# A selective-scan and mixture-of-experts block on eight cores: who places the seeds of the second half's scans, and one bias product for a first layer in place of two

## The chip, the cores and the metric

The kernel runs on the eight cores of one Trainium2 chip. Each core computes one sequence of the batch, and no core waits for another. The metric is the device time of the slowest core in microseconds, as a median over runs. The engines of a core are TensorE (PE, with its weight loads as PEld), VectorE (DVE), ScalarE (ACT), GpSimd (POOL) and SyncE (SP, which here only issues transfers). Each takes its instructions in program order.

## The reference, cut to what matters

A sequence has 512 steps of 128 channels. The first part is a layer norm and a selective scan with 32 states per channel, the second a layer norm and a mixture of 16 experts (two per token) beside a shared expert.

```python
A = -jnp.exp(jnp.clip(A_log, -5.0, 2.0))
Bm = xs @ B_w.T + B_b
Cm = xs @ C_w.T + C_b
dt = jnp.clip(jax.nn.softplus(xs @ dt_w.T + dt_b), 0.001, 0.2)
def step(state, inp):
    x_t, dt_t, B_t, C_t = inp
    A_bar = jnp.exp(dt_t[:, :, None] * A[None])
    B_bar = dt_t[:, :, None] * B_t[:, None, :]
    state = jnp.clip(state * A_bar + B_bar * x_t[:, :, None], -10.0, 10.0)
    y = jnp.einsum('bn,bdn->bd', C_t, state)
...
h = jax.nn.silu(xf @ W1[e] + b1[e]) * (xf @ W11[e] + b11[e])
y = y + (h @ W2[e] + b2[e]) * gates[:, e, None]
```

## The kernel before

**Tiling.** The time axis is cut into two halves of 256 steps, each half into four chunks of 64 (`KC` = 4, `CHUNK` = 64). The 32 states are cut into five groups of 6, 7, 7, 6 and 6 (`SIZES`). A group of one half is a *step* (ten in all), one chunk of a step is a *unit*: 40 units, numbered 0 to 39, of which 20 to 39 are half 1. In a step the chunk number k runs from 0 to 3. So in half 1 units 20, 24, 28, 32 and 36 have k = 0.

**A unit.** ScalarE writes exponentials of the summed step sizes into two PSUM banks, each value twice (`exp`, line 795, 6 or 7 instructions). VectorE multiplies them with the rows of B (`d`, line 985), then runs one scan with a clip over all states of the unit (`scan`, line 991). The scan's row per state is `SEG` = 129 elements: one *seed* and 64 pairs. The seed of a unit with k > 0 is the last state of the unit before it times a ratio `R` (`seed`, line 975, VectorE). For k = 0 it comes from the saved states of half 0 (`SC`), placed by ScalarE (line 799). VectorE then multiplies the scanned states with the rows of C (`prod`, line 1001), and TensorE sums these products over the states (`ysum`, line 585). GpSimd has prepared the rows of B and C ahead (`ub`, line 451, and `wc`, line 462, which needs the inverses `IV` of ScalarE, `inv`, line 809). The rows of B and C are spread over all partitions by DMA from a small table in HBM, one transfer per step and operand.

**What runs beside it.** In half 1 the experts of half 0's tokens run in the same units, one expert x per unit, x = 0 in unit 24: `h1` and `h11` are the two first layers (lines 612 and 615, TensorE), `act1` the tanh (line 864, ScalarE), `q` and `hid` the two products that give the hidden layer (lines 1072 and 1086, VectorE), `gate` the gate (line 530, GpSimd) and `second` the second layer (line 642, TensorE). Unit u works on `hid(x)`, `h11(x+1)`, `second(x)`, `q(x+2)`, `gate(x+2)`, `h1(x+4)` and `act1(x+4)`. After half 1 come the end of the attention part of half 1 and its experts, mostly TensorE.

**The order.** `schedule()` writes one list of items by hand. Each engine walks through the list and issues what is its own, so the order of two items of the same engine is the order in the list. In a unit of half 1 this gives on VectorE: hid, seed, prod (of the unit before), d, q, scan. On TensorE: h11, ysum, second, h1. On ScalarE: the exponentials of the next unit, now and then a conversion of weights (`hi`, line 831, four in half 1), the tanh, and one or two inverses (none in the last step). `exp` of unit u waits for `prod` of unit u-2, since there are two pairs of PSUM banks; `h11(x+1)` waits for `hid(x)`; `act1` waits for its `h1`; `d` waits for the exponentials of its unit.

Of the kernel before, what the change touches and what calls it, by code (L numbers as in the profile page):

```python
# [6 lines left out]
F32 = mybir.dt.float32  # L7
# [41 lines left out]
SEG = 2 * CHUNK + 1  # L49
# [25 lines left out]

def schedule():
# [16 lines left out]
    def unit(u, beside=(), experts=None, late=(), before_d=(), last=False):  # L93
# [13 lines left out]
        if u > 1:  # L107
            out += [("prod", 0 if u == 2 else u - 1), ("wc", u)]
# [11 lines left out]
        if x is not None:  # L120
            out += q(x + 2) * (x + 2 < NE) + h1(x + 4) * (x + 4 < NE)
# [72 lines left out]
def build(nc, x, consts, wmod, wexp, b2, out):  # L194
    items = schedule()
    with ExitStack() as ctx:
# [40 lines left out]
        DT, C0, CC, U = sb("DT", T), sb("C0", T), sb("CC", T), sb("U", T)  # L237
        kap = sb("kap", NB * KC)
        bcb = sb("bcb", 1)
        BC = sb("BC", T, F32, 2 * N)  # L240
# [3 lines left out]
        DD = [sb(f"DD{i}", GM * SEG) for i in range(2)]  # L244
# [10 lines left out]
        acc = sb("acc", TB)  # L255
        S = [sb(f"S{i}", MH * TB) for i in range(SRING)]
        HID = [sb(f"HID{i}", MH * TB) for i in range(2)]
        fy = sb("fy", TB)
# [3 lines left out]
        with ExitStack() as ring:  # L262
            def rows_of(name, count):
                return [ring.enter_context(nc.sbuf_tensor(f"{name}{i}", [P, GM * TB], F32)) for i in range(count)]

            Bt, Ct, IV = rows_of("Bt", BRING), rows_of("Ct", CRING), rows_of("IV", IRING)
# [38 lines left out]
        BCD = nc.dram_tensor("bc_rows", (NB * 2 * N, TB), F32).ap()  # L305
        GD = nc.dram_tensor("gate_rows", (E, TB), F32).ap()

        names = """g_first clipped c0_ready saved seed_ready shift_ready experts_set ld_x ld_ct ld_id ld_c1 ld_c2 ld_m1 ld_m2 dve_own act_own mexp_set d_set xc_set var_ready rstd_ready
# [19 lines left out]

        def tiles(ap, w=D):
            return ap.rearrange("p (j d) -> p j d", d=w)  # L330
# [11 lines left out]
        def segs(t, n):  # L342
            return t[:, 0:n * SEG].rearrange("p (n e) -> p n e", e=SEG)

        def chunk(t, n, k):

            return t[:, 0:n * TB].rearrange("p (n t) -> p n t", t=TB)[:, :, k * CHUNK:(k + 1) * CHUNK]
# [14 lines left out]
        def _(sp):  # L362
# [10 lines left out]
            def rows(step, row0, tile):  # L373
# [4 lines left out]
                return sp.dma_start(tile[:, 0:n * TB], src.unsqueeze(0).broadcast_to([P, n * TB]))  # L378

            def store_rows(b):  # L380
                sp.wait_ge(s("bc_ready"), b + 1)
                sp.dma_start(BCD[b * 2 * N:(b + 1) * 2 * N, :], blk(BC, b)).then_inc(bc_stored[b], 16)
# [34 lines left out]
        def _(pool):  # L417
# [9 lines left out]
            for t in DD:  # L427
                gp.memset(segs(t, GM)[:, :, 0:1], HUGE).then_inc(s("d_set"), 1)
# [15 lines left out]
            for what, i in items:  # L444
                if what == "ub" and i:
# [7 lines left out]
                    if i == 14:  # L453
                        own.wait()
                        gp.tensor_tensor(tiles(XG[:, :]), tiles(X[:, :]), gbias[:, :].unsqueeze(1).broadcast_to([P, TT, D]),
                                         ALU.add).then_inc(s("xg_done"), 1)
                elif what == "wc":
# [4 lines left out]
                    gp.tensor_tensor(r, r, chunk(IV[step % IRING], n, k), ALU.mult).then_inc(s("wc_done"), 1)  # L462
# [751 lines left out]
```

## Time and profile before

| what | us |
|---|---|
| median of three runs | 242.93 |
| range of these runs | 242.58 to 243.04 |
| the profiled execution's own time | 245.28 |
| its span (slowest core, 6) | 243.5 |
| spans of the eight cores in it | 238.1 to 243.5 |
| busy in it: PE, DVE, ACT, POOL | 182.9, 194.4, 154.4, 139.6 |

The times in the rows below are from that one execution, on core 6. It took 2.35 us longer than the median of the runs, and its cores differ by 5 us, so a sum made from its rows is a difference to be put on top of either number. A row's second number is the duration of the instructions on it. Neighbours on one engine overlap by some tens of nanoseconds in these records, so periods are best read from start to start.

### The profile page before, as it was taken

How to read it: one execution, taken by the hardware profiler on the slowest of the kernel's cores; microseconds unless marked ns; L12 is line 12 of the kernel's file. 1: busy time of each engine (PE TensorE's matmuls, PEld its weight loads, DVE VectorE, ACT ScalarE, POOL GpSimd, SP SyncE). 2: the span in 40 equal slices, each digit the busy share in tenths (PEclk: the TensorE clock that was granted, in tenths of full speed). 3: DMA queues.
4: the chain of work that ended last, by engine and by line, in shares of the span. 5: the costliest groups of instructions: out<-in, count | busy, mean ns of one | idle time of the engine just before them, and what ended most of it. 6: DMA issues, size and time to landing. Idle time of an engine off the chain costs nothing.

```text
span 243.5 us, 3865 instructions; the slowest of 8 cores (238.1 to 243.5 us)
## 1 busy us (share of the span) xinstructions
PE 182.9 (75%) x1130; PEld 163.5 (67%) x1130; DVE 194.4 (80%) x371; ACT 154.4 (63%) x437; POOL 139.6 (57%) x154
## 2 busy tenths in 40 slices
PE   0785042553361699788999999999788699999993
PEld 0544042553251697677988788888687599999993
DVE  2468599999999998777999999999968357566665
ACT  2377899988786868465779786787609722423340
POOL 4200776889996933631977597969862014545500
PEclk9999659555578555979999999999999859999999
DMA  6308997699999999704243802620000000000000
GB/s 157 88 11 171 209 265 230 73 252 311 278 286 239 284 308 289 242 0 90 73 122 24 280 26 34 161 46 22 0 3 1 0 0 24 0 0 3 3 3 22
DMA packets 11205, 28.18 MB, mean 116 GB/s; under 512 B 3344, under 2 KB 5808, under 8 KB 11184
## 3 DMA queue, kind: packets, MB, share of 16 engines
q1 hardware_dynamic: 10576, 26.92, 41.8%
q10 hardware_dynamic: 608, 1.01, 1.8%
q8 instruction: 9, 0.15, 0.3%
q14 instruction: 12, 0.10, 0.2%
HBM read 27.52 MB, written 0.41 MB: 115 GB/s over the span
## 4 chain that ended last, share of the span: by engine, by line
PE 29%; POOL 20%; DVE 16%; issue 16%; DMA 11%; ACT 5%; SPq 0%; POOLq 0%; DVEq 0%; ACTq 0%
DMA Ct<-bc_rows 7%; POOL Ct L462 6%; POOL Bt L451 6%; DVE e L991 6%; PE y_sum L585 5%; PE e L642 3%; PE f L609 3%; PE y_sum L642 3%; PE f L604 3%; ACT W1H L831 3%; PE f L605 3%; POOL S L530 3%; PE f L615 2%; DMA GR<-gate_rows 2%; DMA X<-in_x 2%
## 5 line engine op out<-in xcount | busy, mean ns | idle before, releaser
L585 PE MATMUL y_sum<-Ct,y_order 128*128 128x128 f32 (+1 forms) x280 | 50.3, 343 | 39.4 <-DVE Ct L1001 39.4
L585 PEld LDWEIGHTS y_sum<-Ct,y_order 128*128 128x128 f32 x280 | 47.5, 252 | 43.2 <-DVE Ct L1001 30.5
L795 ACT ACTIVATE e<-CC,absA 128x128 f32<-128x128 f32 x217 | 65.6, 354 | 9.8 <-DVE Ct L1001 8.0
L991 DVE TENSOR_TENSOR_SCAN e<-DD,e 128x774 f32<-128x774 f32 (+1 forms) x34 | 63.6, 1870 | 0.3
L462 POOL TENSOR_TENSOR Ct<-Ct,IV 128x384 f32<-128x384 f32 (+1 forms) x40 | 42.1, 1054 | 17.8 <-ACT IV L809 16.3
L451 POOL TENSOR_TENSOR Bt<-Bt,U 128x384 f32<-128x384 f32 (+1 forms) x39 | 41.4, 1064 | 15.2 <-DMA Bt<-bc_rows 15.2
L615 PE MATMUL f<-h2T,WE 128*128 128x256 f32 x144 | 37.9, 386 | 0.0
L520 POOL TENSOR_TENSOR W1L<-WE,W1H 128x512 fp32r<-128x512 f32 x16 | 20.5, 1283 | 26.4 <-DVE HID L1091 19.8
L867 ACT ACTIVATE S<-f,WE 128x256 f32<-128x256 f32 x36 | 15.1, 470 | 29.4 <-PE f L609 29.4
L809 ACT ACTIVATE IV<-CC,negA 128x256 f32<-128x256 f32 x64 | 28.9, 496 | 0.5 <-ACT gT L849 0.5
L642 PE MATMUL y_sum<-WE,HID 128*128 128x128 f32 x208 | 27.9, 277 | 0.7 <-DVE HID L1086 0.5
L642 PEld LDWEIGHTS y_sum<-WE,HID 128*128 128x128 f32 x208 | 25.4, 192 | 1.6 <-DVE HID L1086 0.9
L615 PEld LDWEIGHTS f<-h2T,WE 128*128 128x128 f32 x144 | 25.1, 194 | 2.1
L1001 DVE TENSOR_TENSOR Ct<-e,Ct 128x384 f32<-128x384 f32 (+1 forms) x34 | 19.8, 582 | 5.2 <-POOL Ct L462 2.4
L530 POOL TENSOR_TENSOR S<-S,GR 128x512 f32<-128x512 f32 x16 | 20.3, 1272 | 6.0 <-DMA GR<-gate_rows 4.1
L864 ACT ACTIVATE S<-f 128x512 f32<-128x512 f32 x18 | 10.7, 597 | 17.2 <-PE f L615 16.1
L612 PE MATMUL f<-bsel,brows 100*128 100x256 f32 x72 | 17.8, 330 | 4.1 <-DVE HID L1086 2.8
L985 DVE TENSOR_TENSOR DD<-e,Bt 128x384 f32<-128x384 f32 (+1 forms) x33 | 19.0, 576 | 1.7 <-ACT f L795 1.7
L612 PEld LDWEIGHTS f<-bsel,brows 100*128 100x128 f32 x72 | 11.4, 194 | 9.3 <-DVE HID L1086 7.3
L604 PE MATMUL f<-h2H,W1H 128*128 128x256 f32 x54 | 15.9, 314 | 1.7 <-ACT h2H L825 1.7
L605 PE MATMUL f<-h2H,W1L 128*128 128x256 f32 x54 | 15.0, 297 | 0.0
L831 ACT CAST W1H<-WE 128x512 fp32r<-128x512 f32 x18 | 9.8, 611 | 6.8 <-PE y_sum L585 6.8
(209 smaller groups left out, 304.3 us busy)
## 6 DMA issues: line engine op xcount, KB each, us to landing
WE<-in_wexp SPq DMA_DIRECT2D x18, 386.0 KB, 15.1
Bt<-bc_rows SPq DMA_DIRECT2D x6, 768.0 KB, 8.1
Ct<-bc_rows SPq DMA_DIRECT2D x6, 768.0 KB, 11.9
Bt<-bc_rows SPq DMA_DIRECT2D x4, 896.0 KB, 14.1
Ct<-bc_rows SPq DMA_DIRECT2D x4, 896.0 KB, 14.8
GR<-gate_rows SPq DMA_DIRECT2D x12, 128.0 KB, 3.5
GR<-gate_rows ACTq DMA_DIRECT2D x1, 512.0 KB, 4.7
cs<-in_consts SPq DMA_DIRECT2D x1, 336.0 KB, 3.9
```

The lines of the kernel that those rows point to most:

```text
L451: gp.tensor_tensor(r, r, u.unsqueeze(1).broadcast_to([P, n, CHUNK]), ALU.mult).then_inc(s("ub_done"), 1)
L462: gp.tensor_tensor(r, r, chunk(IV[step % IRING], n, k), ALU.mult).then_inc(s("wc_done"), 1)
L530: gp.tensor_tensor(t, t, gate_tile(n).unsqueeze(1).broadcast_to([P, MH, TB]), ALU.mult).then_inc(s("sg_ready"), 1)
L585: last = mm(YSA[:, cols], y_order[:, :], Ct[step % CRING][:, j * TB + cols.start:j * TB + cols.stop], start=first and j == 0, stop=False, ...
L604: mm(to[m], W1H[e][:, part[m]], h2H[:, :], start=m == 0, stop=False, skip_group_check=True)
L605: mm(to[m], W1L[e][:, part[m]], h2H[:, :], start=False, stop=False, skip_group_check=True)
L612: mm(to[m], brows[1 if c0 else 0][0:KB, :], bsel[0:KB, e * MH + m:e * MH + m + 1].broadcast_to([KB, TB]), start=m == 0, stop=False, skip_g ...
L615: last = mm(to[m], W[e][:, part[m]], h2T[b][:, :], start=False, stop=m == MH - 1, skip_group_check=True)
L642: last = mm(to[:, j * D:(j + 1) * D], HID[x % 2][:, m * TB + j * P:m * TB + (j + 1) * P], W[e][:, 2 * H + m * D:2 * H + (m + 1) * D], star ...
L795: last = A(eb(i)[:, j * SEG + 1:(j + 1) * SEG].rearrange("p (t w) -> p t w", w=2), c, ACT.Exp, scale=absA[:, n0 + j:n0 + j + 1])
L809: A(IV[step % IRING][:, j * TB:(j + 1) * TB], blk(CC, b), ACT.Exp, scale=negA[:, FIRST[g] + j:FIRST[g] + j + 1]).then_inc(s("inv_done"), 1)
L991: own(V.tensor_tensor_scan(e, DD[i % 2][:, 0:n * SEG], e, 0.0, ALU.subtract, ALU.min))
```

## The change

**Seeds.** In units with k > 0 of steps 6 to 9 (`by_act(u)`: units 25 to 27, 29 to 31, 33 to 35 and 37 to 39, twelve in all) VectorE no longer computes the seed. Each chunk of the tables of B, C, C0, CC and DT gets one more column (`CW` = 65, `TW` = 260 for a half). GpSimd copies the ratios into that column of the C rows once per step (line 503). The scan's row in half 1 grows from 129 to 131 elements, so that its last element is the last state in the right scale, and `prod` in these units is 65 wide: its 65th column is the seed of the next unit. ScalarE copies it into the PSUM bank (line 846). The two tiles `DD` are cleared again at the change of halves (`d_again`, GpSimd), and the tables' rows in HBM are 260 instead of 256 numbers long.

**Order.** In these units `prod` of the unit before moves ahead of `hid`; the seed's copy on ScalarE stands behind it and ahead of the next exponentials. The items of the experts ahead (`q`, `gate`, `h1`, `act1`) move behind the inverses.

**Bias.** The two bias products of a first layer (256 columns each) become one of 512 columns.

The pieces of the diff are, in this order: the rule and the order of a unit (`schedule`), the ratios (GpSimd, at `wc` of a step's first chunk), the bias (TensorE, `first_layer`), the seed's copy (ScalarE), and `d` and `prod` (VectorE). Left out are the views of the wider tables and the new memsets at the start.

```diff
+def by_act(u):
+    return u % KC > 0 and u >= HALF + KC
...
         else:
+            if by_act(u):
+                out += [("prod", u - 1), ("seed", u)]
             if x is not None:
                 out += [("hid", x)] + [("h11", x + 1)] * (x + 1 < NE)
-            out += [("seed", u)]
+            if not by_act(u):
+                out += [("seed", u)]
...
-            out += [("prod", 0 if u == 2 else u - 1), ("wc", u)]
+            out += [("prod", 0 if u == 2 else u - 1)] * (not by_act(u)) + [("wc", u)]
+            out += [("d_again", u - HALF + 1)] * (HALF - 1 <= u <= HALF)
...
-        if x is not None:
-            out += q(x + 2) * (x + 2 < NE) + h1(x + 4) * (x + 4 < NE)
+        experts_ahead = [] if x is None else q(x + 2) * (x + 2 < NE) + h1(x + 4) * (x + 4 < NE)
+        if not by_act(u):
+            out += experts_ahead
...
+        if by_act(u):
+            out += experts_ahead
         out += [("scan", u)]
...
+                    if k == 0 and by_act(i + 1):
+                        pool.wait_ge(s("r_ready"), b + 1)
+                        gp.tensor_copy(Ct[step % CRING][:, 0:n * TW].rearrange("p (n k t) -> p n k t", k=KC, t=CW)[:, :, 0:KC - 1, CHUNK],
+                                       R[b][:, :].rearrange("p (k n) -> p k n", n=N)[:, n0:n0 + n, 1:KC]).then_inc(s("ratio_in"), 1)
...
-                for m in range(MH):
-                    mm(to[m], brows[1 if c0 else 0][0:KB, :], bsel[0:KB, e * MH + m:e * MH + m + 1].broadcast_to([KB, TB]),
-                       start=m == 0, stop=False, skip_group_check=True)
+                mm(dst.rearrange("p (m t) -> p m t", m=MH), brows[1 if c0 else 0][0:KB, :],
+                   bsel[0:KB, e * MH:(e + 1) * MH].unsqueeze(2).broadcast_to([KB, MH, TB]), start=True, stop=False, skip_group_check=True)
...
+                elif what == "seed" and by_act(i):
+                    step, k, b, n0, n = where(i)
+                    act.wait_ge(s("prod_done"), i)
+                    nc.scalar.copy(segs(eb(i), n, b)[:, :, 0], chunk(Ct[step % CRING], n, k - 1, CW)[:, :, CHUNK]).then_inc(s("seeded"), 1)
...
+                    if by_act(i):
+                        dve.wait_ge(s("seeded"), sum(by_act(v) for v in range(i + 1)))
...
-                    r = chunk(Ct[step % CRING], n, k)
-                    V.tensor_tensor(r, segs(eb(i), n)[:, :, 2:SEG:2], r, ALU.mult).then_inc(s("prod_done"), 1)
+                    w = CW if i + 1 < NU and by_act(i + 1) else CHUNK
+                    if w == CW:
+                        dve.wait_ge(s("ratio_in"), sum(by_act(j * KC + 1) for j in range(step + 1)))
+                    r = chunk(Ct[step % CRING], n, k, w)
+                    V.tensor_tensor(r, segs(eb(i), n, b)[:, :, 2:2 * w + 1:2], r, ALU.mult).then_inc(s("prod_done"), 1)
```

ScalarE before, from the exponentials for unit 25 to the inverses of unit 26 (`e_0`, `e_1` are the PSUM pairs, `S` the tanh's result, `IV` the inverses):

```order
L795 ACTIVATE e_1<-CC,absA 128x128 x6
L864 ACTIVATE S0<-f0 128x512 [waits h1_ps,hid_done]
L809 ACTIVATE IV1<-CC,negA 128x256 [waits c_ready,wc_done] x2
L795 ACTIVATE e_0<-CC,absA 128x128 [waits c_ready,prod_done]
L795 ACTIVATE e_0<-CC,absA 128x128 x6
L864 ACTIVATE S1<-f12 128x512 [waits h1_ps,hid_done]
L809 ACTIVATE IV1<-CC,negA 128x256 [waits c_ready,wc_done] x2
```

ScalarE now, the same stretch and up to unit 27's seed (`L846` is the seed's copy out of the products in `Ct`):

```order
L837 ACTIVATE e_1<-CC,absA 128x130 x6
L910 ACTIVATE S0<-f0 128x512 [waits h1_ps,hid_done]
L855 ACTIVATE IV1<-CC,negA 128x256 [waits c_ready,wc_done] x2
L846 COPY e_1<-Ct0 128x7 [waits prod_done]
L837 ACTIVATE e_0<-CC,absA 128x130 [waits c_ready,prod_done]
L837 ACTIVATE e_0<-CC,absA 128x130 x6
L855 ACTIVATE IV1<-CC,negA 128x256 [waits c_ready,wc_done] x2
L910 ACTIVATE S1<-f12 128x512 [waits h1_ps,hid_done]
L846 COPY e_0<-Ct0 128x7 [waits prod_done]
```

Three copies per step are new. The copy for unit 25 (k = 1) stands behind the tanh and both inverses of unit 24; the copy for unit 26 directly behind the tanh of unit 25, whose inverses have moved ahead of it.

VectorE before, from hid of unit 25 to hid of unit 26:

```order
L1086 SCALAR_TENSOR_TENSOR HID1<-f12,S1 128x512 [waits q_done,h11_ps]
L975 TENSOR_TENSOR e_1<-e_0,R1 128x7 [waits dve_own,exp_done]
L1001 TENSOR_TENSOR Ct0<-e_0,Ct0 128x7x64 [waits dve_own,wc_done]
L985 TENSOR_TENSOR DD1<-e_1,Bt0 128x7x64 [waits ub_done,exp_done]
L1072 SCALAR_TENSOR_TENSOR S3<-S3,f12 128x512 [waits a1_ready]
L991 SCALAR_TENSOR_TENSOR e_1<-DD1,e_1 128x903 [waits d_done,dve_own]
L1086 SCALAR_TENSOR_TENSOR HID0<-f12,S2 128x512 [waits sg_ready,h11_ps,second_done]
```

VectorE now, from the scan of unit 24 to hid of unit 26:

```order
L1041 SCALAR_TENSOR_TENSOR e_0<-DD0,e_0 128x917 [waits d_done,dve_own]
L1054 TENSOR_TENSOR Ct0<-e_0,Ct0 128x7x65 [waits ratio_in,dve_own,wc_done]
L1139 SCALAR_TENSOR_TENSOR HID1<-f12,S1 128x512 [waits q_done,h11_ps]
L1035 TENSOR_TENSOR DD1<-e_1,Bt0 128x7x64 [waits seeded,ub_done,exp_done]
L1125 SCALAR_TENSOR_TENSOR S3<-S3,f12 128x512 [waits a1_ready]
L1041 SCALAR_TENSOR_TENSOR e_1<-DD1,e_1 128x917 [waits d_done,dve_own]
L1054 TENSOR_TENSOR Ct0<-e_1,Ct0 128x7x65 [waits ratio_in,dve_own,wc_done]
L1139 SCALAR_TENSOR_TENSOR HID0<-f12,S2 128x512 [waits sg_ready,h11_ps,second_done]
```

The seed is gone, the product stands between scan and hid, and d waits for ScalarE's copy (`seeded`).

## Rows read from the trace of the kernel before

**Rows 1.** Stretches: us, then busy us (x count) of PE, PEld, DVE, ACT, POOL; clock; DMA

```profile
130.20:147.80 17.60, 16.54 (x110) 14.29 (x109) 17.29 (x24) 13.37 (x41) 13.89 (x13) 1.00 0.46 121
163.80:180.30 16.50, 14.90 (x103) 13.17 (x102) 15.81 (x24) 8.60 (x24) 15.07 (x14) 1.00 0.04 8
```

**Rows 2.** Timeline, VectorE, unit 34: start us, us, engine, line, what [idle before]

```profile
155.72 0.68 DVE L1086 SCALAR_TENSOR_TENSOR HID<-f,S 128x512 f32<-128x512 f32 x1
156.31 0.16 DVE L975 TENSOR_TENSOR e<-e,R 128x6 f32<-128x6 f32 x1
156.58 0.56 DVE L1001 TENSOR_TENSOR Ct<-e,Ct 128x384 f32<-128x384 f32 x1
157.05 0.56 DVE L985 TENSOR_TENSOR DD<-e,Bt 128x384 f32<-128x384 f32 x1
...
158.11 1.77 DVE L991 TENSOR_TENSOR_SCAN e<-DD,e 128x774 f32<-128x774 f32 x1
159.79 0.68 DVE L1086 SCALAR_TENSOR_TENSOR HID<-f,S 128x512 f32<-128x512 f32 x1
```

**Rows 3.** Timeline, VectorE, unit 36 (k = 0, no seed) and the next hid

```profile
163.85 0.67 DVE L1086 SCALAR_TENSOR_TENSOR HID<-f,S 128x512 f32<-128x512 f32 x1
...
167.65 0.67 DVE L1086 SCALAR_TENSOR_TENSOR HID<-f,S 128x512 f32<-128x512 f32 x1
```

**Rows 4.** Timeline, VectorE, unit 30 (7 states) and the next hid

```profile
138.87 0.67 DVE L1086 SCALAR_TENSOR_TENSOR HID<-f,S 128x512 f32<-128x512 f32 x1
...
139.73 0.62 DVE L1001 TENSOR_TENSOR Ct<-e,Ct 128x448 f32<-128x448 f32 x1
140.27 0.61 DVE L985 TENSOR_TENSOR DD<-e,Bt 128x448 f32<-128x448 f32 x1
...
143.34 0.67 DVE L1086 SCALAR_TENSOR_TENSOR HID<-f,S 128x512 f32<-128x512 f32 x1
```

**Rows 5.** Timeline, VectorE, unit 39: the one product directly behind its scan

```profile
178.49 1.77 DVE L991 TENSOR_TENSOR_SCAN e<-DD,e 128x774 f32<-128x774 f32 x1
180.36 0.56 DVE L1001 TENSOR_TENSOR Ct<-e,Ct 128x384 f32<-128x384 f32 x1
```

**Rows 6.** Timeline, TensorE's h1 of unit 34 and ScalarE behind it

```profile
159.12 0.47 PE L612 MATMUL f<-bsel,brows 100*128 100x256 f32 x2
...
159.43 1.03 PE L615 MATMUL f<-h2T,WE 128*128 128x256 f32 x4
...
160.56 0.60 ACT L864 ACTIVATE S<-f 128x512 f32<-128x512 f32 x1 [1.14 <-DVE HID L1086]
...
161.05 0.90 ACT L809 ACTIVATE IV<-CC,negA 128x256 f32<-128x256 f32 x2
...
161.85 1.81 ACT L795 ACTIVATE e<-CC,absA 128x128 f32<-128x128 f32 x6
```

**Rows 7.** Timeline, ScalarE: a copy of seeds for k = 0

```profile
163.60 0.14 ACT L799 COPY e<-SC 128x6 f32<-128x6 f32 x1
```

**Rows 8.** Timeline, ScalarE: tanh of unit 31, whose ysum has four states

```profile
148.39 0.60 ACT L864 ACTIVATE S<-f 128x512 f32<-128x512 f32 x1 [1.49 <-PE f L615]
```

**Rows 9.** Timeline, step 6: scan of unit 24, tanhs of units 24 and 26, hid of 26

```profile
114.83 2.04 DVE L991 TENSOR_TENSOR_SCAN e<-DD,e 128x903 f32<-128x903 f32 x1
...
118.43 0.60 ACT L864 ACTIVATE S<-f 128x512 f32<-128x512 f32 x1 [1.65 <-PE f L615]
...
121.24 0.67 DVE L1086 SCALAR_TENSOR_TENSOR HID<-f,S 128x512 f32<-128x512 f32 x1
...
126.90 0.60 ACT L864 ACTIVATE S<-f 128x512 f32<-128x512 f32 x1 [1.33 <-PE f L615]
```

**Rows 10.** Timeline, the start: first load of B rows issued, GpSimd's first product with C

```profile
17.72 0.35 SPq L378 DMA_DIRECT2D Bt<-bc_rows  x1
...
29.05 1.95 POOL L462 TENSOR_TENSOR Ct<-Ct,IV 128x384 f32<-128x384 f32 x2 [1.48 <-DMA Ct<-bc_rows]
```

**Rows 11.** Timeline, GpSimd at the change of halves

```profile
89.70 1.00 POOL L462 TENSOR_TENSOR Ct<-Ct,IV 128x384 f32<-128x384 f32 x1 [3.90 <-ACT IV L809]
```

More of the change, by code:

```diff
@@ L48 @@
 HALF = NU // NB
-SEG = 2 * CHUNK + 1
+CW = CHUNK + 1
+TW = KC * CW
+SEG = [2 * CHUNK + 1, 2 * CW + 1]
 BRING = CRING = 3
@@ L243, in build @@
         SC = sb("SC", N)
-        DD = [sb(f"DD{i}", GM * SEG) for i in range(2)]
+        DD = [sb(f"DD{i}", GM * SEG[1]) for i in range(2)]
         yg = sb("yg", TB)
@@ L262, in build, with rows_of @@
         with ExitStack() as ring:
-            def rows_of(name, count):
-                return [ring.enter_context(nc.sbuf_tensor(f"{name}{i}", [P, GM * TB], F32)) for i in range(count)]
-            Bt, Ct, IV = rows_of("Bt", BRING), rows_of("Ct", CRING), rows_of("IV", IRING)
+            def rows_of(name, count, w):
+                return [ring.enter_context(nc.sbuf_tensor(f"{name}{i}", [P, GM * w], F32)) for i in range(count)]
+            Bt, Ct, IV = rows_of("Bt", BRING, TW), rows_of("Ct", CRING, TW), rows_of("IV", IRING, TB)
         for e in range(DEDICATED, NE):
@@ L421, in _ @@
             gp.memset(XC[:, :], 0.0).then_inc(s("xc_set"), 1)
+            own(gp.memset(restart, 1.0))
+            own.wait()
+            gp.memset(restart[:, 0:TW:CW], 0.0).then_inc(s("restart_set"), 1)
+            gp.memset(DT[:, CHUNK::CW], 0.0).then_inc(s("restart_set"), 1)
+            gp.memset(BC[:, :], 0.0).then_inc(s("restart_set"), 1)
             for t in bcols:
@@ L456, in _ @@
                                          ALU.add).then_inc(s("xg_done"), 1)
+                elif what == "d_again":
+                    pool.wait_ge(s("prod_done"), HALF - NB + i + 1)
+                    own(gp.memset(DD[i][:, :], 0.0))
+                    own.wait()
+                    gp.memset(segs(DD[i], GM, 1)[:, :, 0:1], HUGE).then_inc(s("d_set"), 1)
                 elif what == "wc":
@@ L580, in _, with y_sum @@
             pe.wait_ge(s("order_ready"), 1)
-            def y_sum(step, states, cols, first):
+            def y_sum(step, states, k0, k1, first):
                 for j in states:
-                    last = mm(YSA[:, cols], y_order[:, :],
-                              Ct[step % CRING][:, j * TB + cols.start:j * TB + cols.stop],
+                    row = Ct[step % CRING][:, j * TW:(j + 1) * TW].rearrange("p (k t) -> p k t", t=CW)
+                    last = mm(chunks(YSA[:, 0:TB])[:, k0:k1, :], y_order[:, :], row[:, k0:k1, 0:CHUNK],
                               start=first and j == 0, stop=False, skip_group_check=True)
@@ L656, in _ @@
                         pe.wait_ge(s("yg_done"), 1)
-                    last = y_sum(step, states, slice(k0 * CHUNK, k1 * CHUNK), new)
+                    last = y_sum(step, states, k0, k1, new)
                     if k1 == KC and states[-1] == SIZES[step % NG] - 1:
@@ L934, in sums @@
                 own.wait()
[L935 removed]
+                own(V.tensor_tensor_scan(C0[:, b * TW:(b + 1) * TW], restart, DT[:, b * TW:(b + 1) * TW], 0.0, ALU.mult, ALU.add))
                 own.wait()
[L937 to L938 removed]
+                V.tensor_tensor(c, c0, c0[:, :, m:m + 1].broadcast_to([P, KC, CW]), ALU.subtract
                                 ).then_inc(s("c_ready"), 1)
[L940 removed]
+                V.scalar_tensor_tensor(out=chunks(blk(U, b)), in0=dt, scalar=-1.0 / LIMIT, in1=chunks(blk(XS, b)),
                                        op0=ALU.mult, op1=ALU.mult).then_inc(s("u_ready"), 1)
@@ L963, in _ @@
                     n = SIZES[0]
-                    V.tensor_tensor(segs(DD[0], n)[:, :, 1:SEG:2], B0_PS.rearrange("p (n t) -> p n t", t=CHUNK),
+                    V.tensor_tensor(segs(DD[0], n, 0)[:, :, 1:2 * CHUNK:2], B0_PS.rearrange("p (n t) -> p n t", t=CHUNK),
                                     U[:, 0:CHUNK].unsqueeze(1).broadcast_to([P, n, CHUNK]), ALU.mult).then_inc(s("ub0_done"), 1)
                     dve.wait_ge(s("ub0_done"), 1)
-                elif what == "seed":
+                elif what == "seed" and not by_act(i):
                     step, k, b, n0, n = where(i)
                     dve.wait_ge(s("exp_done"), i + 1)
-                    to = segs(eb(i), n)[:, :, 0]
+                    to = segs(eb(i), n, b)[:, :, 0]
                     if k:
@@ L994, in _ @@
                     own.wait()
[L995 removed]
+                    V.tensor_copy(SC[:, n0:n0 + n], segs(eb(i), n, b)[:, :, SEG[b] - 1]).then_inc(s("saved"), 1)
                 elif what == "prod":
```

86 lines of the change are left out of this document (47 added, 39 removed).

## The prediction

> **What bounds the kernel now.** I read the page first (busy shares, the 40 slices, the chain that ended last), then the windows of half 1, the waits there, and the timeline of a few units engine by engine, since the change works almost only in units 24 to 39. In the windows VectorE is busy for 17.29 of 17.60 us and 15.81 of 16.50 us, with TensorE close behind at 16.54 and 14.90 [rows 1]. The timeline shows why: hid, seed, prod, d, q and scan follow each other without a gap, and the next hid comes 4.07 us after the last one [rows 2]. With 7 states it is 4.47 us [rows 4], and for k = 0, which has no seed on VectorE, 3.80 us [rows 3]. So VectorE sets the pace of half 1, and the seed costs 4.07 - 3.80 = 0.27 us, the same as the distance from its start to the start of prod (156.31 to 156.58 [rows 2]).
>
> TensorE hides behind this by little. After hid starts, its four jobs of the unit (h11, ysum, second, h1) and the hand-over take until the tanh can start: 155.72 to 160.56, 4.84 us [rows 2, 6]. That is later than the start of the next hid at 159.79. Today nobody minds: the tanh's result is wanted two units later, and behind it on ScalarE stand only inverses and exponentials with time to spare. ysum has three products in most units and four in k = 3 of a 7-state step and k = 1 of the step after it. There the tanh starts 5.05 us after hid (143.34 [rows 4] to 148.39 [rows 8]).
>
> **The change part by part.** The profile has half 1 in steps 6 to 9, and I go by starts in the unit, with hid's start as zero.
>
> *VectorE's own work.* A seeded unit loses 0.27 us. But prod now stands directly behind the scan whose result it reads. An instruction that does not depend on the scan starts before the scan's recorded end (158.11 + 1.77 = 159.88, hid at 159.79: -0.09 [rows 2]). One that does starts behind it (178.49 + 1.77 = 180.26, prod at 180.36: +0.10 [rows 5]). That is 0.19, rounded 0.20 us, for each of the twelve units. The scan gets two elements more per state: 2.04 against 1.77 us for 129 elements more [rows 9, 5] is 2.1 ns each, so 12 or 14 elements are 0.03 us, in all twenty units of half 1. The 65th column of prod is 6 or 7 elements, under 0.01 us. A seeded unit gains 0.27 - 0.20 - 0.03 = 0.04 us, a unit with k = 0 loses 0.03: 0.09 us less per step, 0.36 in four steps. The scans of step 5 cost 4 x 0.03 = 0.1 us.
>
> By the Trainium skill (VectorE: DVE Perf Modes, The DRAIN you can't avoid) the pipeline empties between any two instructions and a semaphore in between costs nothing extra, so the 0.20 us would be nothing; the two row pairs above disagree. That rule is part of a rival below.
>
> *ScalarE's new copy.* The copy itself is cheap, 0.14 us [rows 7]. What counts is what it stands behind. In program order it is behind the tanh of the unit before, and that tanh waits for h1, the last of TensorE's four jobs, which start only when hid of that same unit has ended. And what waits for the copy is d, on the engine that sets the pace. So d of the next unit starts no earlier than: 4.84 us after hid (tanh starts), less what the bias saves, plus 0.49 (160.56 to 161.05, tanh to next start [rows 6]), plus the copy 0.14, plus a hand-over of 0.10 as in rows 5. The bias: two products and their weights take 0.31 us (159.12 to 159.43 [rows 6]). One of 512 columns streams as many columns and saves a weight load and a start. I take 0.05 us for each of the two first layers, 0.10 per unit. The bounds are 0 (same columns) and 0.31 (one of two products is free, both layers). This gives **5.47 us** after hid. Behind k = 0 the two inverses (161.05 to 161.85, 0.80 us [rows 6]) stand ahead of the copy too: **6.27 us**.
>
> *What d would need.* Without that wait the new cycle with 6 states is: hid to d 0.59 (as from hid to its next instruction now, 155.72 to 156.31); d to next hid 2.74 as now (157.05 to 159.79 [rows 2]) plus 0.20 + 0.47 (prod to d, 156.58 to 157.05) + 0.03 = 3.44. With 7 states it is 3.07 (140.27 to 143.34) plus 0.20 + 0.54 + 0.03 = 3.84 [rows 4]. For k = 0, prod stays between hid and d: hid to d 0.59 + 0.47 = 1.06, or 0.59 + 0.54 = 1.13.
>
> Step 8 (6 states). k = 0: next hid at 1.06 + 3.44 = 4.50, d ready at 5.09, the copy allows 6.27: stall 1.18. k = 1: d at 0.59 + 1.18 = 1.77, next hid 5.21, d ready 5.80, copy 5.47 (5.68 with four products): none. k = 2: d at 0.59, next hid 4.03, ready 4.62, copy 5.47: stall 0.85. k = 3 hands over to a k = 0, whose seeds come from the saved states: none. Sum 2.03 us. Step 7 (7 states), the same way: 4.97, 5.56 against 6.27, stall 0.71; then none; 4.43, 5.02 against 5.47, stall 0.45: 1.16 us. Step 9 has no inverses and its last tanh in unit 37: unit 37 stalls 5.47 - 5.09 = 0.38, unit 38 (d at 0.97, next hid 4.41, ready 5.00) 0.47, unit 39 none: 0.85 us. Step 6: scan of unit 24 at 114.83 gives hid of unit 25 at 114.83 + 2.04 + 0.03 + 0.10 + 0.54 = 117.54 and d ready at 118.13. The tanh of unit 24 starts at 118.43 [rows 9], 0.10 earlier by the bias, then 0.49 + 0.80 + 0.14 + 0.10: d at 119.86, stall 1.73. Unit 26 has none. TensorE has the gates' bias in unit 26, whose tanh starts 5.66 us after hid (121.24 to 126.90 [rows 9]): the copy allows 5.66 - 0.10 + 0.73 = 6.29 against 5.02, stall 1.27. Sum 3.00 us.
>
> That makes eight stalls, 3.00 + 1.16 + 2.03 + 0.85 = **7.0 us**. With VectorE's own 0.36 us less, half 1 grows by 6.7. About half of the 0.69 us in which VectorE idles in step 9 now (15.81 busy of 16.50 [rows 1]) is a wait that would fall into a stall; it gives 0.3 back: 6.4 us.
>
> *GpSimd.* The ratio's copy (6 or 7 times 3 numbers, four times) and the two clearings fall into idle time: 3.90 us stand ahead of its product at 89.70 [rows 11]. The new memsets at the start run before the first data arrive. If this cover were gone, a clearing would cost 1.0 us at most, the price of its product over about as many elements [rows 11]. GpSimd stays under VectorE: 13.89 of 17.60 us [rows 1].
>
> *The transfers.* Rows are 1.6% longer. Only the start waits for them: the first rows of C are in at 29.05, 11.3 us after the first issue at 17.72, and GpSimd waited 1.48 us [rows 10]. 1.6% of 11.3 is 0.2 us, which I take, between 0 (cover) and 1.5 (as long a wait again, should rows that are no multiple of 1 KB go slower). By the Trainium skill (DMA: Bandwidth & Descriptors, How a descriptor splits into AXI transactions) a descriptor that does not start at a 256 B boundary pays extra beats: 6144 B are 192 beats, 6240 B then up to 203, an estimated 0.6 us in place of 0.2; no row here shows it.
>
> **The sum.** 6.4 + 0.1 + 0.2 = 6.7 us. The profiled execution's span of 243.5 becomes 250.2, its time of 245.28 about 252.0. On the median of 242.93 it is **249.6 us**. What follows half 1 starts when VectorE's last scan is done and moves as a whole.
>
> **The rivals.**
>
> *Partly hidden.* h1 comes sooner than I think, for instance because the bias saves all of its 0.31 us per unit, or ScalarE's copy is handed over faster. With 0.45 us less on the way the eight stalls shrink to 1.28, 0.82, 0.26, 0, 0.73, 0.40, 0 and 0.02, together 3.5 us; less 0.66 and plus 0.3 as above this is 3.1 more, 246.0. Against it: tanh after hid is 4.84 us in row after row, and it is read, not modelled.
>
> *The copy is always in time, and nothing else changes.* Then VectorE's 0.36 less stands against 0.3 for the scans of step 5 and the transfers: 242.9, no change. It would need the tanh to be issued behind the copy, which the order contradicts.
>
> *Faster, the other side.* The copy is in time and prod behind its scan pays nothing for the dependence: 12 x 0.27 = 3.2 us less, against 20 x 0.03 for the scans and 0.2 for the transfers: 2.4 less, 240.5. It decides from the point where the copy's 5.47 falls below about 4.4 us. The Trainium skill's rule on the DRAIN, named above, is the second half of this one.
>
> *TensorE's clock.* TensorE works 3.9 of about 4.5 us per unit instead of 4.0 of 4.1. It held its upper level (1.00, 2.4 GHz) at 14.90 busy of 16.50 us [rows 1]. If the granted clock fell to 1.2 GHz for one unit, its four jobs would take 3.9 us more, and more stalls would follow: 253 or above.
>
> **How the numbers follow.** Forecast 0.66 (its own range 247.3 to 251.5: 0 to 0.31 for the bias over eight stalls, 0 to 1.5 for the transfers, hand-overs of 0.05 to 0.15); partly hidden 0.16; clock 0.03; no change 0.06; faster 0.09. About 0.2% (0.5 us) is what a measurement of this kernel can tell from no change, so faster 0.09, same 0.06, slower 0.85. The range goes from 243.5 (the lower end of the partly hidden case) to 251.5 and leaves out 0.18.
>
> **What the changed profile would show.** Idle time of VectorE ahead of d in units with k = 1 and k = 3, over 1 and about 0.5 to 0.9 us, released by ScalarE's copy, and the copy directly behind a tanh that waited for h1. Scan to prod starts 0.1 behind the scan's end. TensorE idle for half a microsecond per unit, waiting for hid. The stretch before unit 24 within 0.5 us of now. I am wrong if the copies come before the tanhs end, if d starts right behind hid, or if the lost time stands before unit 24 or behind the last scan.

## The result, and the profile after

| | before | after |
|---|---|---|
| median, us | 242.99 | 252.24 |
| lowest and highest run, us | 242.58 to 244.23 | 251.28 to 253.44 |
| ratio, 95% interval | | 1.037 (1.031 to 1.044) |
| profiled execution: time, span of the slowest core | 245.28, 243.5 | 251.28, 249.4 |
| profiled execution: mean span of the eight cores | 240.4 | 247.9 |

The changed kernel is 9.25 us slower. The forecast was 249.6 us, 6.7 more than before, with a range up to 251.5. The direction and the place were right; the size lies 0.74 us beyond the range. Ratios and mean spans, here and below, leave out executions in which the cores of one die ran slower than the others.

The waits of VectorE in half 1, changed kernel, core 6 (us in total, times, longest):

```profile
DVE DD L1035 <- ACT e L846: 7.3, 8, 1.8
DVE S L1125 <- ACT S L910: 0.8, 1, 0.8
DVE Ct L1054 <- POOL Ct L503: 0.4, 1, 0.4
```

Eight waits of d for ScalarE's copy, 7.3 us, where the prediction had eight with 7.0. The timeline of units 32 and 33 shows one being made (core 6; start us, us, engine, line, what, and in brackets the idle time before it):

```profile
150.45 0.67 DVE L1139 SCALAR_TENSOR_TENSOR HID<-f,S 128x512 f32<-128x512 f32 x1
...
152.63 1.79 DVE L1041 TENSOR_TENSOR_SCAN e<-DD,e 128x786 f32<-128x786 f32 x1
...
153.84 0.46 PE L653 MATMUL f<-bsel,brows 100*128 100x512 f32 x1
...
154.14 1.03 PE L656 MATMUL f<-h2T,WE 128*128 128x256 f32 x4
...
154.51 0.57 DVE L1054 TENSOR_TENSOR Ct<-e,Ct 128x390 f32<-128x390 f32 x1
154.99 0.68 DVE L1139 SCALAR_TENSOR_TENSOR HID<-f,S 128x512 f32<-128x512 f32 x1
155.27 0.60 ACT L910 ACTIVATE S<-f 128x512 f32<-128x512 f32 x1 [1.20 <-PE f L656]
...
155.76 0.90 ACT L855 ACTIVATE IV<-CC,negA 128x256 f32<-128x256 f32 x2
...
156.56 0.16 ACT L846 COPY e<-Ct 128x6 f32<-128x6 f32 x1
...
156.85 0.56 DVE L1035 TENSOR_TENSOR DD<-e,Bt 128x384 f32<-128x384 f32 x1 [1.18 <-ACT e L846]
```

Read it backwards. d of unit 33 waits 1.18 us for the copy. The copy's operand was there from 155.08 (prod, 154.51 + 0.57), but ahead of it on ScalarE stand the tanh, which began only at 155.27 when h1 was done, and two inverses. The tanh starts 4.82 us after the hid of its unit (150.45 to 155.27); before it was 4.84 [rows 2, 6].

The second thing is TensorE's clock. These are two stretches (180 to 184 and 184 to 187 us) of core 6 and then of core 5 of the same execution (us, then busy us of PE, PEld, DVE, ACT and POOL; then the granted clock, the DMA share and GB/s):

```profile
180.00:184.00 4.00, 2.15 (x16) 1.84 (x15) 3.91 (x6) 1.39 (x5) 2.70 (x3) 0.94 0.00 0
184.00:187.00 3.00, 3.00 (x13) 2.73 (x12) 2.50 (x3) 0.00 (x0) 1.84 (x2) 0.51 0.00 0
```

```profile
180.00:184.00 4.00, 2.13 (x15) 1.83 (x15) 3.91 (x6) 1.15 (x4) 2.94 (x3) 1.00 0.00 0
184.00:187.00 3.00, 3.00 (x28) 2.97 (x27) 2.25 (x2) 0.00 (x0) 1.60 (x2) 1.00 0.00 0
```

On core 6 the granted clock was 0.51 of full speed, the level of 1.2 GHz, and 13 rows of matmuls fit where core 5 has 28. (The drop on core 6 begins at 183.6, so its first stretch shows 0.94.) TensorE had been idle for almost half of the four microseconds before on both. What it costs is seen at the end of half 1, changed kernel, core 6:

```profile
183.54 1.90 PE L656 MATMUL f<-h2T,WE 128*128 128x256 f32 x4
...
185.23 2.95 PE L628 MATMUL y_sum<-Ct,y_order 128*128 128x128 f32 x18
...
186.04 0.56 DVE L1054 TENSOR_TENSOR Ct<-e,Ct 128x384 f32<-128x384 f32 x1
...
190.01 0.42 DVE L1070 SCALAR_TENSOR_TENSOR yg<-y_sum,ZG 128x256 f32<-128x256 f32 x1 [3.41 <-PE y_sum L628]
```

From the last prod to yg, VectorE's first product with the finished sum of y, 3.97 us pass, on the cores without the drop 2.31, before 2.20. Between 112 us and the last prod no core of the kernel before fell below 1.00; in the changed kernel five of eight did, two near 125 us and three near 184 us. On the two cores with the early drop the eight waits for the copy are 8.9 us instead of 7.3, so a drop costs 1.6 to 1.7 us on its core in either place.

### The profile page after: what moved, and what is told of

Its sections match the earlier page's. It is cut to its first block and busy times, and to the rows that moved or that the text cites. A ratio compares the mean times of both kernels' runs of the same rounds, so it can differ in the third digit from the quotient of the medians.

```text
span 249.4 us, 3795 instructions; the slowest of 8 cores (245.7 to 249.4 us)
## 1 busy us (share of the span) xinstructions
PE 179.9 (72%) x1094; PEld 158.9 (64%) x1094; DVE 194.7 (78%) x359; ACT 156.4 (63%) x449; POOL 137.5 (55%) x166
## 5 line engine op out<-in xcount | busy, mean ns | idle before, releaser
L837 ACT ACTIVATE e<-CC,absA 128x130 f32<-128x130 f32 (+1 forms) x217 | 65.9, 356 | 9.5 <-DVE Ct L1054 7.5
L1041 DVE TENSOR_TENSOR_SCAN e<-DD,e 128x786 f32<-128x786 f32 (+3 forms) x34 | 64.1, 1886 | 0.3
L484 POOL TENSOR_TENSOR Bt<-Bt,U 128x384 f32<-128x384 f32 (+1 forms) x39 | 38.7, 993 | 16.5 <-DMA Bt<-bc_rows 16.5
L500 POOL TENSOR_TENSOR Ct<-Ct,IV 128x384 f32<-128x384 f32 (+1 forms) x40 | 39.3, 984 | 12.5 <-ACT IV L855 11.2
L656 PEld LDWEIGHTS f<-h2T,WE 128*128 128x128 f32 x144 | 27.7, 192 | 3.1
L653 PE MATMUL f<-bsel,brows 100*128 100x512 f32 x36 | 17.1, 476 | 11.2 <-DVE HID L1139 10.1
L1054 DVE TENSOR_TENSOR Ct<-e,Ct 128x384 f32<-128x384 f32 (+3 forms) x34 | 19.9, 585 | 4.1 <-POOL Ct L500 1.1
L653 PEld LDWEIGHTS f<-bsel,brows 100*128 100x128 f32 x36 | 6.8, 189 | 17.7 <-DVE HID L1139 15.6
```

The costliest lines, as they stand in the source:

```text
L484: gp.tensor_tensor(r, r, u.unsqueeze(1).broadcast_to([P, n, CHUNK]), ALU.mult).then_inc(s("ub_done"), 1)
L500: gp.tensor_tensor(r, r, inverse(IV[step % IRING], n, k), ALU.mult).then_inc(s("wc_done"), 1)
L653: mm(dst.rearrange("p (m t) -> p m t", m=MH), brows[1 if c0 else 0][0:KB, :], bsel[0:KB, e * MH:(e + 1) * MH].unsqueeze(2).broadcast_to([K ...
L656: last = mm(to[m], W[e][:, part[m]], h2T[b][:, :], start=False, stop=m == MH - 1, skip_group_check=True)
L837: last = A(eb(i)[:, j * SEG[b] + 1:(j + 1) * SEG[b]].rearrange("p (t w) -> p t w", w=2), c, ACT.Exp, scale=absA[:, n0 + j:n0 + j + 1])
L1041: own(V.tensor_tensor_scan(e, DD[i % 2][:, 0:n * SEG[b]], e, 0.0, ALU.subtract, ALU.min))
```

## The experiments

Two theories stood against each other for the 9.25 us. *Stalls*: all of it is VectorE waiting for a copy behind a tanh. *Stalls and clock*: TensorE, idle while VectorE stalls, now and then falls to its lower level, and that comes on top. *Width* (longer rows, scans and transfers) was the rival of both. Each group of kernels was timed against the kernel before on the same chip, whose median there was 243.6 to 244.9; ratios compare across groups, microseconds only within one.

**Tanh behind the copy.** The changed kernel with `act1(x + 3)` issued in the next unit, behind its seed:

```diff
+        tanh_now = [] if x is None or x == 0 or x + 3 >= NE else [("act1", x + 3)]
-                out += [("prod", u - 1), ("seed", u)]
+                out += [("prod", u - 1), ("seed", u)] + tanh_now
...
-        ... h1(x + 4) * (x + 4 < NE)
+        ... [("h1", x + 4)] * (x + 4 < NE)
```

> The changed kernel with one edit: the tanh act1(x+4) is issued one place later, directly behind the next unit's copy of the seeds, so that no copy stands behind a tanh. Stall theory: the eight waits of d for the copy (7.34 us in the changed kernel's trace) vanish or shrink under 0.5 us in sum, unit 38 and 26 included, hid to hid 4.03 to 4.07 with 6 states, and the time is 243.0 to 243.7 (before, plus 0.3 for the wider rows, less up to 0.36). If the lower granted clock at the end of half 1 comes with the stalls, it goes too; if it is independent of them the slowest core keeps about 1.8 us of it and the time is 245 or more. Rival, the width of the tables and the transfers carry the loss: the time stays above 247.

Measured: ratio 1.000 (0.995 to 1.005). The waits for the copy are gone and so is the clock's drop in half 1 (none of eight cores). The new waits of VectorE, core 6:

```profile
DVE Ct L1055 <- POOL Ct L504: 1.3, 1, 1.3
DVE S L1126 <- ACT S L911: 0.8, 1, 0.8
DVE Ct L1055 <- POOL Ct L501: 0.5, 1, 0.5
```

One place in ScalarE's order makes the whole loss, as far as the interval of 0.5% tells. Next late is GpSimd, whose copy of the ratios came 1.3 us late for unit 36: it stood behind a conversion's low half that waited for ScalarE.

**Width alone.** `by_act` false everywhere: wide tables and scans, merged bias, seeds and order of before.

```diff
 def by_act(u):
-    return u % KC > 0 and u >= HALF + KC
+    return False
```

> The changed kernel with by_act false everywhere: VectorE computes all seeds in the order of before, while the tables, the transfers, the exponentials and the scans keep the new width and the bias stays one product. Stall theory: 20 scans x 0.03 and 0.2 for the transfers are 0.8 us, less nothing for the bias: 243.3 to 243.9. Rival, the width carries more than thought (an uneven start of rows in the transfers, slower operations over rows of 65): 245 to 248.

Measured: 1.003 (0.998 to 1.008), the mean span of the cores 239.2 against 239.7. The period with 6 states is 4.08 to 4.09 instead of 4.07, as priced, and from hid of unit 24 to the last prod it is 68.0 us instead of 67.7. That the first rows come later does not show: in the mean of the eight cores GpSimd's first product with B starts at 23.8 us against 23.6 before and that with C at 28.8 against 28.4, but the cores of one execution lie up to 4 us apart in the first, and in the changed kernel, with the same wide rows, the means are 23.3 and 28.1. Hid of unit 24 starts at 111.0 in the mean, before at 111.4. Width as the cause of a loss of 9 us is out.

**The bias alone.** The kernel before with one bias product of 512 columns in `first_layer`, as in the change's diff.

> The kernel before with the bias part of the change alone: one product of 512 columns in place of two of 256. In the changed kernel the products behind it start 0.30 us after the merged one starts, and 0.31 after the first of the two before. So my prediction's 0.05 us per first layer should show as 0.01: no stretch of the kernel moves by over 0.3 us, ratio 0.998 to 1.002. Rival, as predicted (0.05 each, 36 first layers, half of them where TensorE is the bound): 0.9 us less, ratio 0.996.

Measured: 1.002 (0.997 to 1.006). In the rows above the products behind the bias start 0.30 us after it (153.84 to 154.14); with two products it was 0.31 [rows 6]. A merged product of the same columns is worth 0.01 us by these rows, not 0.05.

**Prod and seed ahead of hid, on VectorE.** The kernel before; nothing waits for ScalarE's copy.

```diff
+            early = u % KC > 0 and u >= HALF + KC
+            if early:
+                out += [("seed", u), ("prod", u - 1)]
             if x is not None:
                 out += [("hid", x)] + [("h11", x + 1)] * (x + 1 < NE)
-            out += [("seed", u)]
+            if not early:
+                out += [("seed", u)]
```

> The kernel before with one edit: in units with k > 0 from unit 25 on, seed and prod (both on VectorE, seed first) stand ahead of hid, directly behind the scan whose result they read. Nothing waits for ScalarE. Priced by the rows before (start 0.10 behind the scan's end instead of 0.09 ahead of it): 12 x 0.19 to 0.20 = 2.3 us, and another wait of 0.1 to 0.2 per unit where prod and then hid follow each other without a dependence is not expected: 245.3. Rival, a dependent instruction costs nothing more: 243.0. Part of it can be hidden where VectorE waits in the last step: down to 244.8.

Measured: 1.026 (1.018 to 1.034), 5 to 6 us instead of 2.3. Unit 34 of that kernel, VectorE, core 1:

```profile
159.81 0.68 DVE L1090 SCALAR_TENSOR_TENSOR HID<-f,S 128x512 f32<-128x512 f32 x1
...
161.47 1.77 DVE L995 TENSOR_TENSOR_SCAN e<-DD,e 128x774 f32<-128x774 f32 x1
163.34 0.17 DVE L979 TENSOR_TENSOR e<-e,R 128x6 f32<-128x6 f32 x1
163.62 0.56 DVE L1005 TENSOR_TENSOR Ct<-e,Ct 128x384 f32<-128x384 f32 x1
164.09 0.68 DVE L1090 SCALAR_TENSOR_TENSOR HID<-f,S 128x512 f32<-128x512 f32 x1
```

Hid to hid is 4.28 us where it was 4.07: the dependence costs 0.21, twelve times, 2.5 us, as priced. The rest is two kinds of waits that I had not thought of, 2.5 us in sum, of which 0.4 was there before (core 1, us in total, times, longest):

```profile
DVE Ct L1005 <- POOL Ct L466: 1.6, 2, 1.1
DVE e L979 <- ACT e L799: 0.9, 3, 0.4
```

Seed and prod want GpSimd's rows and ScalarE's exponentials one hid earlier. By the Trainium skill (VectorE: DVE Perf Modes, The DRAIN you can't avoid) a wait between two VectorE instructions costs nothing beyond the drain that is always there; these rows disagree by 0.21 us, and so do the scan and prod of the changed kernel (152.63 + 1.79 = 154.42, prod at 154.51, 0.09 behind the end).

**The inverses first, for k = 0 too.** The changed kernel, with the condition that moves the tanh behind the inverses widened:

```diff
-        if by_act(u):
+        if by_act(u) or by_act(u + 1):
             out += experts_ahead
```

> The changed kernel with the two inverses ahead of the tanh in units with k = 0 too (the order that its units with k > 0 have), so the copy of unit k = 1 stands directly behind the tanh. By the working of the prediction, with the path from tanh to d measured as 0.13 longer: the wait at k = 1 shrinks by 0.8 us in steps 6 to 8 (1.87, 0.87 and 1.27 to about 1.1, 0.1 and 0.5), but hid and the tanh behind it come earlier, and part of it comes back at k = 2 and 3 (in step 8 a wait of about 0.5 at k = 2 is new). In sum 1.5 to 2.4 us less than the changed kernel: ratio to before 1.027 to 1.031. Rival, the waits move on whole and the time is that of the changed kernel: 1.037.

Measured: 1.023 (1.014 to 1.032), less than expected. The waits for the copy are 5.3 us in eight (7.3 before this edit), 2.0 less, as worked out. By the middles of the intervals the time fell by about 3.5 us, more than the waits (the intervals, 1.014 to 1.032 and 1.031 to 1.044, just touch), and no core of its profile dropped in half 1. That was the first sign that the stalls bring something else with them.

**Idle matmuls.** Products with a tile of zeros are added to the sum of y ahead of h11, where TensorE waits for hid:

```diff
+            if u >= HALF + KC:
+                out += [("fill", FILL[u - HALF - KC])]
             if x is not None:
                 out += [("hid", x)] + [("h11", x + 1)] * (x + 1 < NE)
...
+                elif what == "fill":
+                    for _ in range(i):
+                        mm(YSA[:, 0:P], y_order[:, :], zeros[:, :], start=False, stop=False, skip_group_check=True)
```

First everywhere, and then only at the end of half 1:

> The changed kernel with idle matmuls added: three products of 128 columns with a tile of zeros, added to the sum of y, ahead of h11 of each unit from 24 to 37, eight in units 38 and 39 and eight behind the last second, where TensorE waits for VectorE. The eight waits of d for the copy stay (7 to 7.5 us). Clock theory: the lower granted clock at the end of half 1 comes from TensorE's idle time there, so it is gone on all cores, the way from the last prod to yg is back from 3.97 to about 2.3 us, and the time is 249.5 to 250.5. Rival, the drop has nothing to do with idle time (or comes with more work): it stays, and the time is 252 or more, since the fills also delay h11 here and there by up to 0.3 us.

> The changed kernel with idle matmuls only where TensorE has little to do at the end of half 1: six products with zeros of 128 columns (0.8 us) ahead of h11 in units 38 and 39 and four behind the last second. Clock theory: the lower granted clock between about 181 and 187 us, on three of eight cores of the changed kernel, comes with TensorE's idle time in units 37 to 39; it is gone on all cores, the slowest core's span is 246 to 247.5 and the ratio to before 1.028 to 1.033. Rival, it does not come from there: the drop stays on some cores, spans up to 249, ratio 1.037 or more. Second rival, the drop goes but the time stays, because the fills delay the last sum by about a microsecond.

Measured: 1.044 (1.037 to 1.051) and 1.044 (1.035 to 1.053), both worse than the changed kernel by their middles (the mean span grew by 11.5 and 10.2 us, that of the changed kernel by 9.0). Everywhere filled, no core dropped, but the fills cost more than they saved: waits of d 8.6 us, and 4.99 us from the last prod to yg. Filled at the end only, no core dropped there, but three did near 125 us, where nothing was filled. Half of the clock theory was met, and the time was missed twice. To separate the two I counted the fills to fit, with the changed kernel once more beside them:

> The changed kernel once more, to have a second set of eight cores beside the next kernel on the same chip. Clock theory: some cores (five of eight in the first profile) show a stretch at a granted clock under 1.00 between 120 and 190 us and have spans about 3 us longer than those without, 248 to 250 against 246. Ratio to before 1.031 to 1.044 as in the first timing.

> The changed kernel with idle matmuls fitted to TensorE's idle time: ahead of h11 in units 24 to 39 stand 0, 0, 12, 0, 4, 5, 6, 2, 0, 3, 6, 0, 1, 4, 1, 12 products with zeros of 128 columns, each 0.13 us, as many as fill the wait for hid in the changed kernel's trace and no more. VectorE's waits for the copy stay as they are (7.3 us in sum). Clock theory: no core drops below 1.00 between 120 and 190 us, all spans are as those of the undisturbed cores (245.5 to 247), and the ratio to before is 1.024 to 1.031. Rival, the idle time is not what the lower clock goes with: drops on some cores, ratio as the changed kernel's on the same chip.

Measured: the changed kernel again 1.038 (1.029 to 1.047), with drops on six of eight cores; fitted 1.029 (1.019 to 1.040), with none. Its trace told why fills had been dear:

```profile
118.99 2.84 PE L781 MATMUL y_sum<-zeros,y_order 128*128 128x128 f32 x24
```

Twelve products are 24 passes and 2.84 us, 0.24 each; I had taken the 0.13 of one row. So I halved them:

> As the kernel with fitted idle matmuls, with about half as many: 0, 0, 7, 0, 3, 3, 4, 1, 0, 2, 4, 0, 1, 3, 1, 7. The trace of that one showed that each product with zeros takes two passes and 0.24 us, not the 0.13 I had counted, so that the twelve ahead of unit 26's and unit 39's h11 lasted 2.84 us and delayed h11 (waits of d 7.8 instead of 7.3 us, yg 0.5 us later). These fit the idle time at 0.24 us each. Clock theory: waits of d for the copy 7.3 to 7.5 us in sum, no core below 1.00 between 120 and 190 us, slowest span about 248.5, ratio to before 1.022 to 1.030. Rival: drops on some cores and 1.034 or more.

Measured: 1.028 (1.021 to 1.035), no drop in half 1 on any core, 2.31 us from the last prod to yg. VectorE's waits are still those of the changed kernel (core 0), and the core's windows are at full clock:

```profile
DVE DD L1046 <- ACT e L857: 7.4, 8, 1.8
DVE yg L1081 <- PE y_sum L635: 1.8, 1, 1.8
```

```profile
104.00:120.00 16.00, 14.46 (x83) 11.70 (x82) 13.11 (x21) 11.75 (x34) 6.73 (x7) 1.00 0.31 93
120.00:190.00 70.00, 67.17 (x442) 60.42 (x441) 60.73 (x80) 44.29 (x134) 48.14 (x49) 1.00 0.19 56
190.00:210.00 20.00, 17.57 (x140) 16.46 (x139) 13.12 (x42) 11.68 (x24) 5.06 (x5) 1.00 0.02 8
```

Core 0 of the changed kernel, the same stretches:

```profile
104.00:120.00 16.00, 13.03 (x71) 10.05 (x69) 13.11 (x20) 11.22 (x34) 7.36 (x8) 1.00 0.30 95
120.00:190.00 70.00, 60.64 (x371) 52.41 (x372) 59.46 (x77) 43.20 (x132) 46.71 (x47) 0.98 0.20 55
190.00:210.00 20.00, 17.55 (x109) 16.31 (x109) 11.15 (x38) 11.00 (x22) 3.40 (x4) 0.83 0.00 1
```

This separates the two causes, because it adds work and takes none away. The mean span of the cores is 246.0 us for this kernel against 239.1 for the kernel before on its chip, 6.9 more, and 248.6 against 239.5 for the changed kernel, 9.0 more. So with the stalls as they are and TensorE kept at work about 2.1 us less is lost. The kernel with fitted fills, in which no core's clock fell in half 1 either, lost 8.6, of which the fills' own delay is 1.0 (0.5 in half 1, 0.5 from the last prod to yg): without it 7.6, and 1.4 for the clock. The ratios say the same, 1.028 against 1.037 and 1.038, but their intervals overlap; 1.4 to 2.3 us is what can be said of the size.

Where the difference lies is seen in the profiled executions (us, mean of the eight cores):

| | before | changed | changed, again | fills halved |
|---|---|---|---|---|
| hid of unit 24 starts | 111.4 | 109.7 | 110.7 | 110.1 |
| from there to yg | 69.9 | 78.7 | 79.1 | 77.7 |
| from yg to the end | 59.0 | 59.5 | 59.6 | 58.3 |

The drops in half 1 make 1.0 to 1.4 us of the mean. Another 1.2 to 1.3 us lies behind half 1, where the clock falls on some cores of the kernel before too. These are the 20 us from about 1.5 us behind yg in the kernel before, first core 6, then core 0:

```profile
184.00:204.00 20.00, 17.57 (x110) 16.35 (x110) 11.08 (x41) 11.66 (x23) 3.14 (x4) 0.83 0.01 1
182.00:202.00 20.00, 17.56 (x136) 16.34 (x136) 13.37 (x46) 12.40 (x25) 4.69 (x5) 1.00 0.02 8
```

Whether the idle matmuls keep the clock up there as well, or this execution was a lucky one, no run tells.

The cores whose clock fell below 1.00 between 112 us and the last prod, by kernel:

| kernel | waits for the copy, us | cores of eight |
|---|---|---|
| before; bias; width; prod early; tanh behind; the two with `lo` moved | none | 0 each |
| inverses first | 5.3 | 0 |
| changed kernel, twice | 7.3; 8.9 where the clock fell near 125 us | 5, 6 |
| changed, filled at the end | 7.3 and more | 3 |
| changed, filled everywhere; fitted; halved | 8.6; 7.8; 7.4 | 0 each |

**A better version.** Tanh behind the copy, and two edits on GpSimd: `lo` one unit behind its `hi`, and the ratios copied two units before the step begins.

```diff
-                beside += [("hi", split), ("lo", split)]
+                beside += [("hi", split)]
                 split += 1
+            elif v > 8 and v % 3 == 1 and split:
+                beside += [("lo", split - 1)]
...
-                    if k == 0 and by_act(i + 1):
+                    if k == 2 and i + 3 < NU and by_act(i + 3):
```

> The changed kernel with the tanh behind the next unit's copy, and two changes to the GpSimd list: the low halves of the weights (lo) stand one unit behind their high halves (hi), so that GpSimd no longer stands 2.5 us behind ScalarE's conversion, and the ratios are copied two units before the step begins. In the trace of the kernel with the tanh moved alone, unit 36's prod waited 1.28 us for the ratios and unit 33's 0.55 for GpSimd's product. Both should go: 1.8 us less than that kernel, ratio to before 0.992 to 0.995 (241.0 to 242.0 against 243.0). Rival, another wait takes their place (q for the tanh, d for the exponentials): ratio 0.998 to 1.002.

> The kernel before with the merged bias and the low halves of the weights one unit behind their high halves on GpSimd, nothing of the seeds. It tells whether the gain of the kernel with the tanh moved and this edit (ratio 0.995) needs ScalarE's seeds. VectorE waits 0.4 us for GpSimd's product once in the kernel before; that would go: ratio 0.997 to 1.000. If the seeds on ScalarE are worth something, it stays above the other's 0.995 by at least 0.001; by the cycle lengths (4.43 and 3.70 against 4.47, 4.95 against 4.19) they are worth 0.1 us per step, 0.0015 in all.

Measured: 0.995 (0.992 to 0.999), a little faster than the kernel before and far faster than the changed one. All that VectorE still waits for in half 1 is this (core 3):

```profile
DVE S L1130 <- ACT S L915: 0.8, 1, 0.8
```

The kernel before with the same `lo` and the merged bias gives 0.997 (0.993 to 1.001). The intervals overlap. Hid of unit 24 to the last prod is 67.7 us in the mean of before's cores, 67.4 in this one and 67.0 with ScalarE's seeds; so the seeds may be worth 0.3 us, but no timing here shows it.

## Why the prediction was right and where it was wrong

*Right: the place and the mechanism.* Eight waits, in the eight units named, all on the copy, at 1.78, 1.34, 0.78, 0.51, 1.18, 0.92, 0.18 and 0.65 us against 1.73, 1.27, 0.71, 0.45, 1.18, 0.85, 0.38 and 0.47. The tanh moved away, they went, and the loss with them.

*Right: VectorE's own work.* Units without a wait have the periods that were worked out (4.43 and 4.02 us hid to hid, 4.43 and 4.03 expected), and 0.21 was measured for the dependence, 0.20 taken.

*Mis-sized: the path from hid to d, the first step that failed.* A recorded wait begins at the end of the instruction before; from start to start, as the prediction reckoned, the eight are 8.1 us, not 7.0. Two terms of the path made this. The bias was to save 0.10 per unit and saves 0.02 (two times 0.01). Copy and hand-over were taken as 0.14 + 0.10, and are 0.29 (156.56 to 156.85). That is 0.13 us for each stall: six of the eight are 0.09 to 0.16 longer than forecast, and the two in step 9 (0.12 shorter, 0.27 longer) were shifted by ratios that came 0.4 us late. The bounds given for these terms were wide enough (0 for the bias, 0.15 for the hand-over, 1.5 for the transfers); together they add 2.5 us and reach 252.1, but the range stopped at 251.5.

*Wrong: the 0.3 us given back in step 9.* The wait there is GpSimd's. It is 0.4 us before and 0.4 us in the changed kernel, now for the ratios. (The tanh wait of 0.8 us in the list stands ahead of unit 24.) So half 1, from hid of unit 24 to the last prod, grew from 67.7 to 75.4 us on cores without an early drop: 7.6, where the prediction had 6.4.

*Wrong, to the other side: 0.3 us for wider scans in step 5 and for the transfers.* In the kernel with width alone nothing is late at unit 24. The changed kernel reaches it 0.7 to 1.7 us earlier in the mean of the cores (110.7 and 109.7 in two profiles, 111.4 before). The cores of one execution lie 2.3 to 5.5 us apart there, so this is as much luck as cause. By the Trainium skill (DMA: Bandwidth & Descriptors, How a descriptor splits into AXI transactions) the estimate for the first rows was 0.6 us; the means at GpSimd's first product with C (28.1 and 28.9 in the two profiles, 28.4 before) can tell neither 0.2 nor 0.6 from nothing.

*Wrong: TensorE's clock as a rival with 0.03, the step that took the time out of the range.* The errors so far nearly cancel, which is luck: with TensorE kept at work the mean span grew by 6.9 us and the ratio was 1.028, and the 6.7 us forecast are 1.028 too. The rest, 1.4 to 2.3 us, is what the rival held and the sum had at nothing. It was given a small chance because TensorE's busy share was high in rows of before. But a change that adds eight stalls to VectorE adds as many to TensorE behind it, and the share to look at was that of the new schedule: 2.15 busy of 4.00 us before the drop. The rival was also built as one of two outcomes. It came on top of the forecast one, on some cores of each profiled execution, and the metric takes the slowest core. Its price, 3.9 us and more stalls, was too high: a drop cost 1.6 to 1.7 us on its core (3.1 on one core of the second profile, where it lasted twice as long).

## What to carry to other kernels

Before a small operation of the pacing engine is handed to another one, find what stands ahead of it there, and what that waits for: an instruction of 0.16 us behind a tanh made half 1 7.6 us longer, and in another place of the same order cost nothing that could be measured. If stalls are forecast on the pacing engine, ask next what its neighbours do in them; where the slowest of eight cores counts, an effect that only some show can be paid in full. When one wait is gone, read the list of waits again for the next late engine: here two edits to GpSimd's order turned even into 0.5% faster (0.1 to 0.8%).

## What the runs showed that I had not expected

TensorE's granted clock fell to 0.51 on some cores and stayed at 1.00 on others with the same work and the same idle time to 0.02 us (2.15 and 2.13 busy of 4.00). It never fell in half 1 in the profiles of the seven kernels without waits for the copy, nor of the one with 5.3 us of them, nor where idle matmuls filled them all. Which core falls stays open. By the Trainium skill (TensorE: Matmul & The Clock Gate, What's actually happening) the chip judges how busy TensorE is over windows that run freely and do not start with the kernel. By that, cores with equal work could differ, and no run here tests it. A matmul of 128 columns of f32 is recorded as two passes of 0.12 us.
